# Rounding by conversion to int16, and seven instead of four convolution pairs off TensorE

**Profile.** One profiled execution on the slowest core, in us unless ns is written; L12 is line 12 of the kernel. 1 busy time (PEld: TensorE's weight loads), 2 busy tenths in 40 slices (PEclk: granted clock), 3 DMA queues, 4 the chain that ended last, 5 costly groups with the idle time before them and its releaser, 6 DMA issues.

```text
span 1324.9 us, 24842 instructions; the slowest of 8 cores (1315.6 to 1324.9 us)
## 1 busy us (share of the span) xinstructions
PE 1147.1 (87%) x8282; PEld 798.2 (60%) x8282; DVE 978.5 (74%) x1550; ACT 709.9 (54%) x1161; POOL 177.3 (13%) x385
## 2 busy tenths in 40 slices
PE   0135577589999999999999999999999999999887
PEld 0023465457676767767676767676767677766443
DVE  3878759796878777786869696868687777757763
ACT  1247879756464656464646455464646465444530
POOL 0000903020202011020201020202020100000000
PEclk9998788789999999999999999999999999999999
DMA  8836813501020101110110101110102000100112
GB/s 235 258 138 222 279 74 130 204 29 65 6 74 19 65 33 65 33 65 32 52 47 33 65 33 65 33 64 33 65 1 72 26 33 33 34 32 33 64 43 70
DMA packets 23453, 97.95 MB, mean 74 GB/s; under 512 B 2848, under 2 KB 5536, under 8 KB 17952
## 3 DMA queue, kind: packets, MB, share of 16 engines
q1 hardware_dynamic: 23328, 96.35, 21.8%
HBM read 79.56 MB, written 16.78 MB: 73 GB/s over the span
## 4 chain that ended last, share of the span: by engine, by line
PE 64%; DVE 16%; issue 8%; DMA 4%; ACT 4%; SPq 1%; POOL 1%; DVEq 1%; ACTq 0%; POOLq 0%
PE psB L335 13%; PE psE L374 13%; PE psF L374 13%; PE psA L335 13%; PE psC L360 4%; PE psD L360 3%; DVE sb_bst L562 3%; DVE sb_qs L722 2%; DMA sb_raw<-w1r 2%; DMA sb_raw<-w2r 2%; DVE sb_raw L540 1%; ACT sb_raw L851 1%; DVE sb_h L653 1%; DVE sb_h L540 1%; DVE sb_yv L670 1%
## 5 line engine op out<-in xcount | busy, mean ns | idle before, releaser
L374 PE MATMUL psE<-sb_w2q,sb_h 128*128 128x512 fp8e4 x1024 | 388.0, 379 | 12.4 <-DVE sb_h L540 6.4
L374 PE MATMUL psF<-sb_w2q,sb_h 128*128 128x512 fp8e4 x1024 | 388.0, 379 | 0.0
L335 PE MATMUL psA<-sb_xqT,sb_w1q 128*128 128x256 bf16 x2048 | 257.0, 281 | 22.6 <-DVE sb_w1q L540 18.5
L335 PE MATMUL psB<-sb_xqT,sb_w1q 128*128 128x256 bf16 x2048 | 254.7, 279 | 21.1 <-DVE sb_w1q L540 16.5
L335 PEld LDWEIGHTS psA<-sb_xqT,sb_w1q 128*128 128x128 fp8e4 x2048 | 205.5, 101 | 77.1 <-issue 25.5
L335 PEld LDWEIGHTS psB<-sb_xqT,sb_w1q 128*128 128x128 fp8e4 x2048 | 204.3, 100 | 74.5 <-issue 23.2
L910 ACT ACTIVATE sb_h<-psC,sb_convb 128x256 f16<-128x256 f32 x192 | 80.8, 475 | 178.8 <-PE psC L360 178.5
L910 ACT ACTIVATE sb_h<-psD,sb_convb 128x256 f16<-128x256 f32 x192 | 80.7, 473 | 175.4 <-PE psD L360 174.3
L374 PEld LDWEIGHTS psE<-sb_w2q,sb_h 128*128 128x128 f16 x1024 | 100.3, 98 | 115.3 <-issue 18.9
L722 DVE TENSOR_TENSOR sb_qs<-sb_h,sb_rb 128x1024 f32<-128x1024 f16 x128 | 156.2, 1220 | 17.0 <-ACT sb_rb L851 9.5
L374 PEld LDWEIGHTS psF<-sb_w2q,sb_h 128*128 128x128 f16 x1024 | 100.3, 98 | 97.5
(11 more groups left out here) (134 smaller groups left out, 1316.6 us busy)
## 6 DMA issues: line engine op xcount, KB each, us to landing
sb_raw<-w2r SPq DMA_DIRECT2D x26, 1024.0 KB, 6.2
sb_xin<-x SPq DMA_DIRECT2D x16, 1024.0 KB, 5.0
sb_raw<-w1r SPq DMA_DIRECT2D x16, 1024.0 KB, 17.3
sb_xres<-x SPq DMA_DIRECT2D x32, 512.0 KB, 4.3
out<-sb_g SPq DMA_DIRECT2D x32, 512.0 KB, 2.9
sb_basis_f<-basis SPq DMA_DIRECT2D x1, 512.0 KB, 9.0
sb_basisT_f<-basisT SPq DMA_DIRECT2D x1, 512.0 KB, 8.9
sb_coef_f<-qc SPq DMA_DIRECT2D x1, 128.0 KB, 3.4
```

The costliest lines, as they stand in the source:

```text
L335: mm = t.matmul(out=psAB[m % 2][:, cc * 256:(cc + 1) * 256], lhsT=w1q[:, 2 * m + cc, dk, :], rhs=xqT[p % 2][:, dk, :], start=(dk == 0), st ...
L374: mm = t.matmul(out=bank[:, 0:512], lhsT=ring[i % 3][:, c, 1 + tl * 128: 129 + tl * 128], rhs=w2q[:, c, o:o + 512], start=(c == 0), stop=( ...
```

**Old kernel.**

| quantity | before |
|---|---|
| median of 3 runs | 1323.03 us (1322.29 to 1323.52) |
| time of the profiled execution | 1326.51 us |
| its span on the slowest core | 1324.9 us |
| TensorE busy | 1147.1 us (87%) |
| VectorE busy | 978.5 us (74%) |
| ScalarE busy | 709.9 us (54%) |
| share of the chain that ended last: PE, DVE, DMA, ACT | 64%, 16%, 4%, 4% |

**Computes.**

```python
xn = _layernorm(x)
s = _L0_attn_ref(xn, ...)            # linear attention with decay, C = 256
g = _silu(_L0_ffn_ref(xn, w1, conv_w, conv_b, w2))
return x + s * g

def act_quant(x):
    scale = 127.0 / clip(max(abs(x), axis=-1), 1e-05)
    return clip(round(x * scale), -128, 127) / scale
def weight_quant(w):
    scale = 1.0 / clip(mean(abs(w)), 1e-05)
    return clip(round(w * scale), -1, 1) / scale
def bit_linear(x, w):
    return act_quant(x) @ weight_quant(w).T
# _L0_ffn_ref:
h = bit_linear(x, w1)                # D = 1024 -> H = 4096
h = depthwise_conv1d(h, conv_w, conv_b)   # 3 taps along the sequence
h = silu(h)
return bit_linear(h, w2)             # H = 4096 -> D = 1024
```

**Change tried.** Values are rounded by a conversion to int16 when they are written. h and x are then copied back from int16 to their float type; the weights' int16 values are clipped to -1 and 1 in one VectorE operation, where there were two. The scratch buffer for h is gone: the int16 values lie in the ring itself. The ring's rows are 260 instead of 258 wide, and their data starts at an even element. Seven pairs go to ScalarE and VectorE instead of four, and a table says for each half of a pair how many steps behind the first linear layer's step of the group after VectorE does it.

```diff
-HSW = GT + 2
+HSW = GT + 4
...
-V_PAIRS = [1, 5, 9, 13]
+V_PAIRS = [1, 3, 5, 9, 11, 13, 15]
+
+V_STEPS = {1: (1, 2), 3: (1, 1), 5: (1, 2), 9: (1, 2), 11: (1, 2), 13: (1, 2),
+           15: (1, 1)}
...
+    def rounded(sl):
+
+        return raw[sl][:, 0:1024].bitcast(I16)
...
         def quant_x(e, tl):
-            chain(ts(xn32[:, tl, :], xn32[:, tl, :], col(R1 + tl), MAGIC,
-                     ALU.mult, ALU.add))
-            ts(xqb[:, tl, :], xn32[:, tl, :], MAGIC, None,
-               ALU.subtract).then_inc(S["xq"], 1)
+            xi = xqb[:, tl, :].bitcast(I16)
+            chain(ts(xi, xn32[:, tl, :], col(R1 + tl), None, ALU.mult))
+            v.tensor_copy(out=xqb[:, tl, :], in_=xi).then_inc(S["xq"], 1)
...
         def quant_w(w, j):
-            chain(ts(raw[s][:, :], raw[s][:, :], MAGIC, MAGIC - 1.0,
-                     ALU.add, ALU.max))
-            ts(dst, raw[s][:, :], MAGIC + 1.0, MAGIC, ALU.min, ALU.subtract,
+            ts(dst, rounded(s), -1.0, 1.0, ALU.max, ALU.min,
                saturate=False).then_inc(S["w2q" if w else "w1q"], 1)
...
         def quant_h(i, k, half):
-                if 8 * i + k:
-                    v.wait_ge(S["hq"], 8 * i + k)
                 v.tensor_tensor(
-                    out=qs[:, :, :], in0=hv,
+                    out=hv.bitcast(I16), in0=hv,
                     in1=rb.ap().unsqueeze(1).broadcast_to([128, 4, GT]),
                     op=ALU.mult).then_inc(S["qm"], 1)
...
-                ts(hv, qs[:, :, :], MAGIC, MAGIC, ALU.add,
-                   ALU.subtract).then_inc(S["hq"], 1)
+                v.tensor_copy(out=hv, in_=hv.bitcast(I16)).then_inc(S["hq"], 1)
...
-                for cc in range(2):
-                    u = k0 - 1 - cc
+                for back in (2, 1):
+                    u = k0 - back
                     if 0 <= u < 16 * NG and u % 16 in V_PAIRS:
-                        conv_v(u // 16, u % 16, cc)
+                        for cc in range(2):
+                            if V_STEPS[u % 16][cc] == back:
+                                conv_v(u // 16, u % 16, cc)
...
         def scale_w(w, j):
-            copy(raw[sl][:, :], raw[sl][:, :],
+            copy(rounded(sl), raw[sl][:, :],
```

More of the change, by code:

```diff
@@ L11 @@
 I32 = mybir.dt.int32
+I16 = mybir.dt.int16
 AF = mybir.ActivationFunctionType
@@ L33 @@
 LF = 8
-MAGIC = 12582912.0
 SEED = float(0x5f3759df)
@@ L110, in build_nc @@
     ring = [sbuf("h%d" % i, [128, HC, HSW], F16) for i in range(3)]
-    slot_at = [zone + 16512 * (s // 2) + 8192 * (s % 2) for s in range(6)]
+    slot_at = [zone + HC * HSW * 2 * (s // 2) + 8192 * (s % 2) for s in range(6)]
     diag_at = top
@@ L118, in build_nc @@
     q_at = top
-    qs = sbuf("qs", [128, 4, GT], F32)
+    top += 4096
     g = sbuf("g", [128, D], F32)
@@ L361, in cv @@
                                   lhsT=diag[:, (2 * j + cc) * 3 + kk, :],
-                                  rhs=ring[i % 3][:, 2 * n + cc, kk:kk + GT],
+                                  rhs=ring[i % 3][:, 2 * n + cc, kk + 1:kk + 1 + GT],
                                   start=(kk == 0), stop=(kk == 2))
@@ L374, in f2 @@
                     mm = t.matmul(out=bank[:, 0:512],
-                                  lhsT=ring[i % 3][:, c, 1 + tl * 128:
-                                                   129 + tl * 128],
+                                  lhsT=ring[i % 3][:, c, 2 + tl * 128:
+                                                   130 + tl * 128],
                                   rhs=w2q[:, c, o:o + 512],
@@ L653, in evict @@
             v.tensor_tensor(
-                out=ring[p % 3][:, 2 * m:2 * m + 2, 1:GT + 1],
+                out=ring[p % 3][:, 2 * m:2 * m + 2, 2:GT + 2],
                 in0=psAB[m % 2][:, 0:512].rearrange("p (a q) -> p a q", a=2),
@@ L670, in conv_v @@
             v.scalar_tensor_tensor(
-                out=y, in0=ring[i % 3][:, c, 0:GT], scalar=convw[:, 3 * c:3 * c + 1],
+                out=y, in0=ring[i % 3][:, c, 1:GT + 1], scalar=convw[:, 3 * c:3 * c + 1],
                 in1=y, op0=ALU.mult, op1=ALU.add).then_inc(S["yw"], 1)
@@ L674, in conv_v @@
             inst = v.scalar_tensor_tensor(
-                out=y, in0=ring[i % 3][:, c, 2:GT + 2],
+                out=y, in0=ring[i % 3][:, c, 3:GT + 3],
                 scalar=convw[:, 3 * c + 2:3 * c + 3],
@@ L715, in quant_h @@
         def quant_h(i, k, half):
-            hv = ring[i % 3][:, 4 * k:4 * k + 4, 1:GT + 1]
+            hv = ring[i % 3][:, 4 * k:4 * k + 4, 2:GT + 2]
             if half == 0:
@@ L902, in silu @@
                 s.wait_ge(S["yd"], q + 1)
-                s.activation(out=ring[i % 3][:, 2 * n:2 * n + 2, 1:GT + 1],
+                s.activation(out=ring[i % 3][:, 2 * n:2 * n + 2, 2:GT + 2],
                              in_=yv[q % 2][:, :, :],
@@ L910, in silu @@
                 inst = s.activation(
-                    out=ring[i % 3][:, 2 * n + cc, 1:GT + 1],
+                    out=ring[i % 3][:, 2 * n + cc, 2:GT + 2],
                     in_=psCD[q % 2][:, cc * 256:(cc + 1) * 256], func=AF.Silu,
@@ L927, in center @@
                 c = 2 * n + cc
-                inst = copy(yv[q % 2][:, cc, :], ring[i % 3][:, c, 1:GT + 1],
+                inst = copy(yv[q % 2][:, cc, :], ring[i % 3][:, c, 2:GT + 2],
                             scale=convw[:, 3 * c + 1:3 * c + 2],
@@ L942, in magnitudes @@
             s.activation(out=(absb if b else acc)[:, :, :],
-                         in_=ring[i % 3][:, 4 * b:4 * b + 4, 1:GT + 1],
+                         in_=ring[i % 3][:, 4 * b:4 * b + 4, 2:GT + 2],
                          func=AF.Abs).then_inc(S["abs"], 1)
@@ L1074, in right_edge @@
                     gp.wait_ge(S["hev"], 16 * i)
-                gp.memset(ring[i % 3][:, :, GT + 1], 0.0).then_inc(S["rh"], 1)
+                gp.memset(ring[i % 3][:, :, GT + 2], 0.0).then_inc(S["rh"], 1)
             else:
@@ L1078, in right_edge @@
                 gp.tensor_copy(out=edge[:, :] if i == 2 else
-                               ring[i % 3][:, :, GT + 1],
-                               in_=ring[(i - 1) % 3][:, :, 1]).then_inc(S["rh"], 1)
+                               ring[i % 3][:, :, GT + 2],
+                               in_=ring[(i - 1) % 3][:, :, 2]).then_inc(S["rh"], 1)
         def left_edge(i, b):
@@ L1085, in left_edge @@
             if last(i):
-                gp.memset(ring[i % 3][:, cs, 0], 0.0).then_inc(S["lh"], 1)
+                gp.memset(ring[i % 3][:, cs, 1], 0.0).then_inc(S["lh"], 1)
             else:
                 gp.wait_ge(S["hev"], 16 * (i + 1) + 2 * b + 2)
-                gp.tensor_copy(out=ring[i % 3][:, cs, 0],
-                               in_=ring[(i + 1) % 3][:, cs, GT]).then_inc(S["lh"], 1)
+                gp.tensor_copy(out=ring[i % 3][:, cs, 1],
+                               in_=ring[(i + 1) % 3][:, cs, GT + 1]).then_inc(S["lh"], 1)
         gp.wait_ge(S["cst"], 2)
@@ L1100, in gpsimd_program @@
                     gp.wait_ge(S["ws2"], 7)
-                    for b in range(len(T_PAIRS) // 2):
+                    for b in range((len(T_PAIRS) + 1) // 2):
                         for n in T_PAIRS[2 * b:2 * b + 2]:
@@ L1118, in gpsimd_program @@
                     gp.wait_ge(S["rh"], 3)
-                    gp.tensor_copy(out=ring[2][:, :, GT + 1],
+                    gp.tensor_copy(out=ring[2][:, :, GT + 2],
                                    in_=edge[:, :]).then_inc(S["re2"], 1)
```

**Effect.** Run time went down by 2.4%.

| quantity | before | after |
|---|---|---|
| median | 1323.28 us | 1291.66 us |
| ratio of after to before, 95% interval | | 0.9759 [0.9742, 0.9776] |
| span of the slowest core in the profiled execution | 1324.9 us | 1289.5 us |
| TensorE busy | 1147.1 us | 1110.8 us (86%) |
| VectorE busy | 978.5 us | 973.1 us (75%) |

The account below looks back on a forecast made before the run. TensorE was taken to set the pace from about 300 us, VectorE before that. The sum was 1323 - 27 (matmuls) + 4 (held-up evictions) - 14 (start) = 1286 us, range 1266 to 1310.

Parts of the forecast that it names:

- the pairs 23 us net: Phases bound by TensorE: three more pairs off TensorE save 27 us, less 4 us for evictions held up in heavy steps.
- the rounding of h and x: VectorE, each phase: eight roundings of h at 0.69 us lose at most some time by reading 2-byte integers; no term in the sum.
- The matmuls taken off TensorE: Each phase: 18 matmuls fewer at 0.109 us save 1.97 us; about 14 of 16 phases bound by TensorE, 27 us.
- VectorE's heavy steps: Steps around the statistics of x: added convolution work on VectorE may hold an eviction up, costing 4 us.
- The way to the other side: Integer forms no faster, evictions delayed: TensorE waits over 3 us in each of 16 phases, about 1335 us; slower, chance 0.06.
- VectorE at 57 of 67 us: Each phase: VectorE goes from about 53 us of 69 to about 57 of 67, still under TensorE.
- The start gains 14 us: Start: 32 weight blocks each lose a 1.23 us VectorE pass, 39 us together; ScalarE's scaling and loads hide most, 14 us counted.

**Why the prediction was right, and where it was not.**

The main cause of the measured 31.6 us is the rounding by int16, not the pairs. With the rounding alone and the four old pairs the kernel took 1295.8 us, 28.4 us less than the kernel before timed beside it (1324.3 us); the weights' part of it alone took it from 1324.3 to 1307.8 us, 16.5 us. With the seven pairs alone and the old roundings it took 1323.6 us, ratio 0.9992. On top of the rounding the pairs added 3 to 4 us. The forecast of 1286 us with 1266 to 1310 held, but in part by luck: it gave the pairs 23 us net, some 19 too many, and it gave the rounding of h and x no time at all, which was worth 12 us (1307.8 us with the weights alone, 1295.8 with all roundings). The two errors had opposite signs.

- *The matmuls taken off TensorE make a steady phase (one of phases 3 to 14) 1.97 us shorter, 27 us in all.* The cost was right to the digit: the three steps that lost a pair are 0.66 us shorter each. What arrived was 0.84 us a phase, and 0.46 of that came with the rounding alone and four pairs. The three pairs thus brought 0.38 us a phase, 4.6 us in twelve, 2.0 us in the last phase and 2.1 us behind it; against that, the stretches up to the end of phase 2 are 4.5 us longer with seven pairs than with four. Why they are longer stays open: with two small pieces moved ahead, phase 1 is as short with seven pairs (67.4 us) as with four (67.5).
- *VectorE's heavy steps may hold up evictions and give back 4 us.* This is the step that failed, in its size and in its place. Of the 1.97 us a phase, 1.97 - 0.38 = 1.59 were given back, 19 us in twelve. No matmul waited for an eviction from 600 to 1100 us. Pair 15 in step 0 and pair 3 in step 4 of VectorE's order pushed two small results back, the column scale and the scaled queries, which TensorE needs in steps 3 and 7: with four pairs and the same rounding it waited for them 0.3 us in seven phases, with seven pairs 4.7 and 5.4 us. Which pair delays which is read from their places in the order. For a third result, the attention mask in step 8, it had waited before the change already. With these three moved ahead of the convolution halves of the same steps, and no operation taken away, TensorE's waits were gone, the old ones too, the phase fell from 69.07 to 66.82 us and the kernel to 1263.0 us. In that order seven pairs instead of four are worth 26.2 us, near what had been forecast for them.
- *The way to the other side: no faster integer forms, and waits of more than 3 us a phase.* The 1335 us given for it take 3.3 us a phase; with 3 us, 16 times, it would be 1330 us. With the seven pairs and the old roundings a wait near that size came about: TensorE waited 19.3 us in seven phases, 2.8 us each, and the pairs brought nothing. The waits were for the same three small results.
- *VectorE at 57 of 67 us stays under TensorE.* True of the sum: it was busy some 80 of 100 us after the change, and 81 to 85 of 100 us in the reordered kernel, in which TensorE does not wait for it. A share of busy time could not tell which of its results come late.
- *The start gains 14 us of the 39 us that the passes take; ScalarE and the loads hide the rest.* Right in the mechanism, and near in size: with the weights' pass alone removed the kernel took 16.5 us less. In phase 0 of that kernel VectorE waited 20.2 us for ScalarE's scaling, before 7.8 us. What the loads hide was not measured apart.
- *The rounding of h and x was counted as load of VectorE, not as time.* It gave 12 us. After the last eviction the chain of work that ended last goes through VectorE for a part: the two passes over h hold 25% of this stretch in it before the change and 14% after. A rounded block of h takes 1.67 us there instead of 2.13, and from the weights alone to all roundings the stretch fell from 106.8 to 101.6 us. In the twelve steady phases the same step took 0.48 us off each, 5.8 us, as TensorE waited less in steps 7 and 8; which of the two roundings did that was not run apart.

The Trainium skill, in "Perfetto Trace Analysis", Optimization Strategy, says of a gap that repeats on the engine which should be saturated that it can mean too little SBUF or PSUM for the next tile, as by the number of buffers. Here it was not that: the same gap in each phase (0.65 us in step 3 of the phase that was read) went away with the buffers unchanged, by an earlier place in another engine's program. The same section's advice, to find which instruction updates the semaphore and let that dependency start sooner, is borne out here: doing so took the kernel from 1291.7 to 1263.0 us.

**What to carry to other kernels.**

Work that moves from the bound engine to one with room must also be placed: go through the small results that the bound engine reads from the other one, step by step, and keep them ahead of the new work in its program. A gain per phase can be read off by steps: those that lost work show the saving, and those that grew show where to look for the wait. Before a saving is multiplied by the number of phases, look at the start and the end by themselves, where another engine can set the pace.

**What the runs showed of the hardware that was not expected.**

The narrower type paid only in the copy back to a 2-byte float. int16 to f16 over 1024 elements took 419 ns where the f32 form took 687 (to bf16 427 and 694). The instruction changed with the type there, from one with arithmetic to a plain copy, and no run parts the two. Clipping int16 into fp8 over 2048 elements took 1223 ns for the second weight matrix, and the old second pass from f32 1227 ns, both with two operations of arithmetic: nothing gained by the read of 2 bytes. The multiplication of f16 by f32 took 1218 ns into int16 and 1219 ns into f32, and ScalarE's scaling of a weight block 1996 ns into either type. The Trainium skill, "DVE: opcode table, instruction layouts, handler registers and perf-mode slots", section 7, says that the fastest mode needs source and destination of 2 bytes and that an fp8 stream does not reach it; both conversions agree with that. What the weights gained is thus the pass that fell away, not a faster pass.
